# Last layer on TensorE: the aggregates of a pair issued ahead of the forms four pairs on, not behind them

## Chip, cores and metric

The kernel runs on one core of one Trainium2 chip. The metric is the device time of one execution in microseconds (us); less is better. TensorE is called PE, VectorE DVE, ScalarE ACT, GpSimd POOL and SyncE SP, as the profile does.

## What is computed

Four graph layers run one after the other on 3327 nodes with 64 features, and all use the same 3327 x 3327 matrix `adj`; a residual and a layer norm follow each. The change lies in the last one. It looks at every pair of nodes, takes the hyperbolic logarithm between them, weighs it by the matrix and sums over the neighbours:

```python
def _L3_gnn_ref(x, adj, weight, bias):
    deg = jnp.maximum(adj.sum(axis=1, keepdims=True), 1e-08)
    w = adj / deg
    log_ij = _logmap(x[:, None, :], x[None, :, :], c)
    agg = jnp.einsum('ij,ijc->ic', w, log_ij)
    transformed = agg @ weight + bias
    origin = jnp.zeros_like(transformed)
    return _expmap(origin, transformed, c)
x = _layernorm(x + _L3_gnn_ref(x, adj, L3_gnn_weight, L3_gnn_bias), axis=-1)
```

In the kernel, the weight of two nodes is a polynomial in a bilinear form of their features. So the layer is: forms (a matmul), a square and a product (elementwise), times the matrix (elementwise), and a sum over the neighbours (a matmul again).

## The kernel before

The 3327 nodes are padded to 26 blocks of 128. The last layer works through seven chunks of its output rows: chunks 0 to 5 have four blocks (512 columns), chunk 6 has the remaining two (256 columns). In each chunk it goes through 13 pairs of input blocks, so there are 91 pairs (`TOTAL6`). Pair 2.8 below is pair 8 of chunk 2; in the code it is q = 34, with `t, h, cnt = step6(q)` giving the chunk, the pair in it and the number of blocks. The code of the five engines is written by hand, each in its own order, and semaphores join them. Each engine takes its instructions in the order of the text.

What one pair goes through:

1. **Forms** on PE (`forms`, lines 841 to 855): two matmuls for each of its two blocks, lines 853 and 854, into a pair of PSUM banks. There are three such pairs of banks (`FORM_PAIRS`), so the forms of a pair wait until the pair three before it has been read by DVE (`s_rdy`, or `mul_v` where DVE does the whole pair).
2. **Square** on ACT (line 1078).
3. **Product** on DVE (line 1622). For pairs 2, 5, 8 and 11 of a chunk (`ON_VECTOR`) DVE also multiplies by the matrix (line 1628, two instructions).
4. **Times the matrix** on POOL for the other nine pairs of a chunk (line 609, two instructions a pair).
5. **Aggregates** on PE (`aggregate`, line 811): float32 matmuls that add the pair's two blocks into the chunk's bank. They wait for `mul_p` or `mul_v`, and count up `s_used`, after which a buffer of the ring of six (`S_PAIRS`) is free again.

The forms run ahead: `for q in range(AHEAD6): forms(q)` issues those of the first four pairs, and then each turn `near(q)` issues the forms of pair q + 4 (`AHEAD6` is 4) and the aggregates of pair q.

Three short pieces of the chunk before are placed between the two, by the pair's number in the chunk: at pair 3 `back6` (line 818: the sums turned back; waits for `e6`, ACT's copy), at pair 8 `turn6` (line 825, two transposes; waits for `z6`), at pair 10 `out6` (line 832, the weights; waits for `c6`, ACT's copy of what `turn6` gave).

`z6` comes from DVE: `gather6` (lines 1499 to 1525) is a generator of seven instructions, and DVE runs pieces of it behind its work on pairs 6, 7, 9 and 10 of the next chunk (line 1630). The last instruction, line 1523, and `z6` stand behind pair 10. ACT's copy of the transposes (`turned6`, line 1043) stands behind its square of pair 12, and DVE reads what `out6` gave (`read6`, line 1529) behind its work on pair 12. In chunk 5 DVE also runs the first part of the final maps and norms (`final_parts`, lines 1547 to 1573). After pair 6.12 PE has three more short pieces, and the rest of the program is a chain of ACT and DVE on the last two blocks. SP loads the matrix for the next chunk while a chunk is worked on.

Of the kernel before, what the change touches and what calls it, by code (L numbers as in the profile page):

```python
# [117 lines left out]
TOTAL6 = (FULL6 + 1) * PAIRS  # L118
FORM_PAIRS = 3
S_PAIRS = 6  # L120
AHEAD6 = 4
# [30 lines left out]
def gnn_kernel(nc, a_blocks, xt, x_nat, wx, early, consts, few, late, tri, out):  # L152
    with ExitStack() as ctx:
# [61 lines left out]
        fold1, fold2, l0w3, bt63 = words(at, 2 * D), words(at + 2 * D, 2 * D), words(at + 4 * D, D), words(at + 5 * D, D)  # L215

        yt_w = [max(cnt for _, cnt in CHUNKS[n::2]) * P for n in range(2)]
        yt = [words(REGION, yt_w[0]), words(REGION + yt_w[0], yt_w[1])]

# [341 lines left out]
        def step6(q):  # L561

            t, h = divmod(q, PAIRS)
            return t, h, STEP6 if t < FULL6 else REST6

        def form_pair(q, w):

            b = 2 + 2 * (q % FORM_PAIRS)
            return banks[:, b:b + 2, 0:w]

        def times_by_vector(q):

            t, h = divmod(q, PAIRS)
            return 2 * (t * len(ON_VECTOR) + sum(v < h for v in ON_VECTOR))

        def times_by_pool(q):
            return 2 * q - times_by_vector(q)
# [37 lines left out]
        def _(pe):  # L615
# [192 lines left out]
            def aggregate(bank, cnt, jb, s):  # L808

                side = jb % 2  # L810
                return pe.matmul(banks[side * D:(side + 1) * D, bank, 0:cnt * P], nf[:, jb, :], s[:, 0:cnt * P],  # L811
                                 start=(jb < 2), stop=(jb >= NB - 2))

            def back6(t, cnt, bank):
                pe.wait_ge(e6, t + 3)
                for i in range(cnt):
                    at = i * (D + 1)
                    last = pe.matmul(banks[:, bank, at:at + D + 1], ot[:, i * P:(i + 1) * P], const("unfold"),
                                     start=True, stop=True)
                last.then_inc(b6, 1)  # L820

            def turn6(t, cnt, bank):
                pe.wait_ge(z6, t + 1)
                for i in range(cnt // 2):
                    last = pe.transpose(banks[:, bank, i * P:(i + 1) * P], agg_flat[:, i * P:(i + 1) * P], ident)
                last.then_inc(t6, 1)

            def out6(t, cnt, bank):

                pe.wait_ge(c6, t + 1)  # L830
                for i in range(cnt // 2):
                    last = pe.matmul(banks[:, bank, i * P:(i + 1) * P], aggt[:, i * P:(i + 1) * P], lw3,
                                     start=True, stop=True)
                last.then_inc(o6, 1)

            def chunk_of(v, t, w):
                if isinstance(t, int):
                    return v[:, t * STEP6 * P:t * STEP6 * P + w]
                return v[:, 0:FULL6 * STEP6 * P].rearrange("p (t w) -> p t w", t=FULL6)[:, t, :]

            def forms(q):

                t, h, cnt = step6(q)
                w = cnt * P
                before = q - FORM_PAIRS
                if before >= 0:
                    if before % PAIRS in ON_VECTOR:
                        pe.wait_ge(mul_v, times_by_vector(before + 1))
                    else:
                        pe.wait_ge(s_rdy, before + 1)  # L850
                for u in range(2):
                    jb, o = 2 * h + u, form_pair(q, w)[:, u]
                    pe.matmul(o, ua[:, jb * P:(jb + 1) * P], chunk_of(va, t, w), start=True, stop=False)  # L853
                    last = pe.matmul(o, ub[:, jb * P:(jb + 1) * P], chunk_of(vb, t, w), start=False, stop=True)  # L854
                last.then_inc(f_done, 1)

            def near(q):
                t, h, cnt = step6(q)
                if q + AHEAD6 < TOTAL6:
                    forms(q + AHEAD6)  # L860
                if t:
                    if h == 3:
                        back6(t - 1, STEP6, (t - 1) % 2)
                    if h == 8:
                        turn6(t - 1, STEP6, (t - 1) % 2)
                    if h == 10:
                        out6(t - 1, STEP6, (t - 1) % 2)
                if h == 0 and t >= 2:
                    pe.wait_ge(y6, t - 1)
                if h in ON_VECTOR:  # L870
                    pe.wait_ge(mul_v, times_by_vector(q + 1))
                else:
                    pe.wait_ge(mul_p, times_by_pool(q + 1))
                for u in range(2):
                    last = aggregate(t % 2, cnt, 2 * h + u, st[q % S_PAIRS][:, u])
                last.then_inc(s_used, 1)

            with pe.If(fast != 0):

                for stage, copied in enumerate((ft_c, ft_v)):  # L880
                    pe.wait_ge(nat, stage + 1)
                    for n, (b0, (_, src, off, k, _)) in enumerate(turns5[stage]):
                        pe.wait_ge(copied, n + RING - 1)
                        for b in range(b0, min(b0 + 8, NB)):
                            last = pe.transpose(turned5(stage, n, k)[:, (b - b0) * P:(b - b0 + 1) * P],  # L885
                                                src[:, b, off:off + k], tri_sb[:, 1, :])
                        last.then_inc(ft_t, 1)
                pe.wait_ge(ft_c, RING + len(turns5[0]))
                pe.wait_ge(ft_v, RING + len(turns5[1]))
                for q in range(AHEAD6):  # L890
                    forms(q)
                for q in range(TOTAL6):
                    near(q)
                for stage in (back6, turn6, out6):
                    stage(FULL6, REST6, FULL6 % 2)
# [38 lines left out]
        def _(act):  # L934
# [150 lines left out]
            with act.If(fast != 0):  # L1085
                for n, (b0, (dst, _, _, k, factor)) in enumerate(turns5[0]):
                    w = min(8, NB - b0) * P
                    act.wait_ge(ft_t, n + 1)
                    act.mul(dst[:, b0 * P:b0 * P + w], turned5(0, n, k)[:, 0:w], factor).then_inc(ft_c, 1)
                early = final_acts(0)  # L1090
                for q in range(TOTAL6):
                    squares(q)
                    if q // PAIRS == FULL6 - 1 and q % PAIRS in (0, 2, 4):
                        next(early, None)
                act.wait_ge(s_used, TOTAL6)
                last_acts(FULL6 % 2)
# [37 lines left out]
        def _(dve):  # L1134
# [502 lines left out]
            with dve.If(fast != 0):  # L1637
# [27 lines left out]
                for n, (b0, (dst, _, _, k, factor)) in enumerate(turns5[1]):  # L1665
                    w = min(8, NB - b0) * P
                    dve.wait_ge(ft_t, len(turns5[0]) + n + 1)
                    dve.tensor_scalar(dst[:, b0 * P:b0 * P + w], turned5(1, n, k)[:, 0:w], factor, None, ALU.mult).then_inc(ft_v, 1)
# [159 lines left out]
```

## Time and profile before

| | us |
|---|---|
| median of 3 runs | 744.34 (740.22, 744.36, 744.34) |
| the profiled execution | 740.87 |
| its span, from the first to the last instruction | 739.1 |
| last layer, forms of pair 0.0 to aggregates of pair 6.12 | 524.2 to 714.5 |
| from there to the end | 24.6 |
| PE busy over the span | 646.0 (87%) |
| DVE busy over the span | 550.6 (74%) |

The times of the rows count from the start of the span. "Busy" is the time in which an engine executes; PE's ends are modelled, so matmuls in a row are best read by the distance of their starts.

### The profile page before, as it was taken

Reading aid. Unit: us, or ns where it says so; the run is one execution under the profiler, and the core shown is the slowest. Engines: PE = TensorE matmul, PEld = TensorE weight load, DVE = VectorE, ACT = ScalarE, POOL = GpSimd, SP = SyncE. Lnnn points to the kernel's source line nnn. Section 1 sums busy time; section 2 is a strip of 40 time slices with the busy share of each in tenths; the row PEclk is TensorE's granted clock in tenths of the full one; section 3 lists DMA queues with packets and bytes.
Section 4 is the critical chain, followed back from the end, with each engine's and each line's share of the span. In section 5 each row is a group of like instructions: output and inputs, shape, how many; then the busy total and the mean of one; then the engine's idle time right before and its main releaser. Section 6 shows DMA issues by size and latency. Waiting matters only on the chain.

```text
span 739.1 us, 10283 instructions
## 1 busy us (share of the span) xinstructions
PE 646.0 (87%) x3632; PEld 284.3 (38%) x3646; DVE 550.6 (74%) x1224; ACT 318.8 (43%) x380; POOL 148.0 (20%) x130
## 2 busy tenths in 40 slices
PE   4589989999979999799999999963899999997860
PEld 4334434444334444344544545432422323322230
DVE  0788988457966888876663694947778888889876
ACT  0000000256665445455523587613455555554452
POOL 0000000000000000000000000000488888876640
PEclk9999999999989999999999999975899999999985
DMA  8999995099963999339999949000009549543001
GB/s 300 403 403 403 406 405 210 23 395 408 410 246 106 410 409 411 137 114 379 410 404 390 371 171 410 10 6 0 1 5 366 205 173 362 223 175 158 0 1 49
DMA packets 68098, 182.38 MB, mean 247 GB/s; under 512 B 4683, under 2 KB 18955, under 8 KB 67979
## 3 DMA queue, kind: packets, MB, share of 16 engines
q1 hardware_dynamic: 51916, 170.17, 59.0%
q10 hardware_dynamic: 16128, 11.51, 4.7%
q8 instruction: 31, 0.51, 0.3%
q14 instruction: 23, 0.19, 0.1%
HBM read 169.31 MB, written 12.35 MB: 246 GB/s over the span
## 4 chain that ended last, share of the span: by engine, by line
PE 59%; DVE 26%; DMA 4%; issue 3%; SPq 3%; ACT 2%; POOL 1%; DVEq 0%; POOLq 0%; ACTq 0%
PE banks L638 23%; PE banks L811 10%; DVE work L1316 6%; PE banks L766 5%; PE banks L853 5%; PE banks L854 4%; DMA slots<-a_blocks 3%; SPq L443 3%; PE banks L774 3%; DVE work L1275 2%; DVE cst L1275 2%; DVE slots L1622 2%; PE banks L621 2%; PE banks L648 1%; PE banks L885 1%
## 5 line engine op out<-in xcount | busy, mean ns | idle before, releaser
L638 PE MATMUL banks<-slots,work 128*64 128x384 f32 (+1 forms) x1664 | 311.2, 525 | 7.5 <-POOLq L586 7.5
L609 POOL TENSOR_TENSOR slots<-slots 128x512 f32<-128x512 f32 (+1 forms) x126 | 147.8, 1203 | 565.5 <-DVE slots L1622 565.3
L638 PEld LDWEIGHTS banks<-slots,work 128*64 128x64 f32 x1664 | 115.4, 139 | 166.6 <-issue 152.5
L1316 DVE SCALAR_TENSOR_TENSOR work<-slots,work 128x384 uint8<-128x384 f32 (+1 forms) x206 | 121.6, 590 | 28.5 <-ACT cst L963 8.3
L1078 ACT ACTIVATE slots<-banks,cols 128x1024 f32<-128x1024 f32 (+1 forms) x91 | 95.6, 1053 | 88.2 <-PE banks L854 72.3
L811 PE MATMUL banks<-slots,work 128*64 128x512 f32 (+1 forms) x364 | 92.9, 591 | 1.4 <-POOL slots L609 1.4
L1622 DVE SCALAR_TENSOR_TENSOR slots<-slots,banks 128x1024 f32<-128x1024 f32 (+1 forms) x63 | 71.2, 1139 | 6.1 <-ACT slots L1078 5.3
L944 ACT COPY work<-banks 128x384 f32<-128x384 f32 (+1 forms) x32 | 16.2, 505 | 137.5 <-PE banks L638 133.1
L963 ACT ACTIVATE work<-work,cols 128x768 uint8<-128x768 uint8 (+1 forms) x60 | 59.2, 987 | 28.8 <-DVE work L1316 11.8
L854 PE MATMUL banks<-slots 80*128 80x512 bf16 (+1 forms) x182 | 66.4, 368 | 2.1 <-issue 1.1
L853 PE MATMUL banks<-slots 128*128 128x512 bf16 (+1 forms) x168 | 61.6, 371 | 6.5 <-DVE slots L1628 3.9
L996 ACT ACTIVATE slots<-slots,cols 128x768 uint16<-128x768 uint8 x54 | 47.2, 927 | 15.0 <-PE banks L774 15.0
L963 ACT ACTIVATE cst<-work,cols 128x768 uint8<-128x768 uint8 (+1 forms) x44 | 43.5, 988 | 19.5 <-DVE work L1316 10.0
L853 PEld LDWEIGHTS banks<-slots 128*128 128x128 bf16 x182 | 17.7, 97 | 85.3 <-issue 23.8
L766 PE MATMUL banks<-slots,work 128*128 128x416 bf16 x216 | 42.7, 340 | 1.7 <-DVE slots L1346 1.7
L1622 DVE SCALAR_TENSOR_TENSOR banks<-slots,banks 128x1024 f32<-128x1024 f32 (+1 forms) x28 | 32.3, 1153 | 12.5 <-ACT slots L1078 10.9
L1628 DVE TENSOR_TENSOR slots<-banks,slots 128x512 f32<-128x512 f32 (+1 forms) x56 | 34.0, 649 | 3.3 <-DVE banks L1622 0.5
L811 PEld LDWEIGHTS banks<-slots,work 128*64 128x64 f32 x364 | 18.3, 135 | 32.6 <-issue 23.4
L947 ACT ACTIVATE small<-small 128x3 f32<-128x3 f32 (+4 forms) x20 | 4.1, 207 | 57.4 <-DVEq L1210 44.9
L766 PEld LDWEIGHTS banks<-slots,work 128*128 128x128 bf16 x216 | 19.0, 98 | 23.2 <-issue 9.2
L648 PE MATMUL banks<-work 128*128 128x128 f32 (+1 forms) x156 | 23.4, 288 | 4.7 <-ACT work L944 4.6
L648 PEld LDWEIGHTS banks<-work 128*128 128x128 f32 x156 | 19.2, 191 | 20.6 <-issue 11.8
(187 smaller groups left out, 607.7 us busy)
## 6 DMA issues: line engine op xcount, KB each, us to landing
slots<-a_blocks SPq DMA_DIRECT2D x73, 1664.0 KB, 19.9
slots<-a_blocks SPq DMA_DIRECT2D x4, 6656.0 KB, 20.7
codes<-work ACTq DMA_DIRECT2D x45, 96.0 KB, 5.9
slots<-codes SPq DMA_DIRECT2D x6, 672.0 KB, 11.0
slots<-codes SPq DMA_DIRECT2D x6, 624.0 KB, 12.8
slots<-a_blocks SPq DMA_DIRECT2D x1, 3328.0 KB, 11.1
codes<-cst ACTq DMA_DIRECT2D x33, 96.0 KB, 5.6
codes<-work ACTq DMA_DIRECT2D x15, 128.0 KB, 5.5
```

What stands on the lines that cost most here:

```text
L609: pool.tensor_tensor(s, s, a6(t % 2, 2 * h + u, cnt), ALU.mult).then_inc(mul_p, 1)
L638: last = pe.matmul(banks[side * D:(side + 1) * D, c % 2, 0:cnt * P], operand[:, order[at], :], a_slot[:, s0:s0 + cnt, order[at], :], start ...
L648: last = pe.matmul(banks[:, 2 + c % 2, i * w:(i + 1) * w], yt[c % 2][:, i * P:(i + 1) * P], turn, start=True, stop=True)
L766: pe.matmul(banks[:, bank, 0:QUARTER], split_of(NB - t)[:, 0, 0:2 * D], wt[u % WEIGHT_RING][:, n * QUARTER:(n + 1) * QUARTER], start=(t == ...
L811: return pe.matmul(banks[side * D:(side + 1) * D, bank, 0:cnt * P], nf[:, jb, :], s[:, 0:cnt * P], start=(jb < 2), stop=(jb >= NB - 2))
L853: pe.matmul(o, ua[:, jb * P:(jb + 1) * P], chunk_of(va, t, w), start=True, stop=False)
L854: last = pe.matmul(o, ub[:, jb * P:(jb + 1) * P], chunk_of(vb, t, w), start=False, stop=True)
L963: act.activation(stage[to][:, 0:2 * w], counts[pair % 3][:, 0:2 * w], ACT.Relu, bias=cols[:, 3:4], scale=-1.0).then_inc(cv, 1)
L996: act.activation(to[:, 0:6 * P].rearrange("p (c w) -> p c w", c=2), code_narrow[e][:, 0:2, at, :], ACT.Relu, bias=cols[:, 11:12] if t else ...
L1078: act.activation(sq[q % 2][:, :, 0:w], form_pair(q, w), ACT.Square, bias=cols[:, 10:11]).then_inc(q_done, 1)
L1316: dve.scalar_tensor_tensor(split(counts[pair % 3][:, u * w:(u + 1) * w], cnt), a_slot[:, s0:s0 + cnt, NB - 1 - (2 * i + u), :], 0.0, split ...
L1622: dve.scalar_tensor_tensor(f if by_vector else s[:, :, 0:w], sq[q % 2][:, :, 0:w], FAR, f, ALU.add, ALU.mult)\
```

## The change

In `near`, the two lines that issue the forms of pair q + 4 move from the start of the turn to its end, behind the aggregates of pair q and behind `back6`, `turn6` or `out6` in the turns that have one. Nothing else changes; the instructions, their waits and the order on DVE, ACT, POOL and SP are the same.

```diff
             def near(q):
                 t, h, cnt = step6(q)
-                if q + AHEAD6 < TOTAL6:
-                    forms(q + AHEAD6)
                 if t:
                     if h == 3:
                         back6(t - 1, STEP6, (t - 1) % 2)
@@ -874,6 +872,8 @@
                 for u in range(2):
                     last = aggregate(t % 2, cnt, 2 * h + u, st[q % S_PAIRS][:, u])
                 last.then_inc(s_used, 1)
+                if q + AHEAD6 < TOTAL6:
+                    forms(q + AHEAD6)
```

On PE at the start of the layer, before: the forms of five pairs stand ahead of the first aggregates. L853 and L854 are forms (four rows a pair), L811 is an aggregate, `weight_pairs_before_a` is `s_rdy`, `times_a_pool` is `mul_p` and `times_a_vector` is `mul_v`.

```order
L853 MATMUL banks<-slots 128x512 [waits weight_pairs_before_a]
L854 MATMUL banks<-slots 128x512
L853 MATMUL banks<-slots 128x512
L854 MATMUL banks<-slots 128x512
L853 MATMUL banks<-slots 128x512 [waits weight_pairs_before_a]
L854 MATMUL banks<-slots 128x512
L853 MATMUL banks<-slots 128x512
L854 MATMUL banks<-slots 128x512
L811 MATMUL banks<-slots,work 64x512 [waits times_a_pool]
L811 MATMUL banks<-slots,work 64x512
```

These are the forms of pairs 0.3 and 0.4 and the aggregates of 0.0. The same place on PE with the change:

```order
L853 MATMUL banks<-slots 128x512 [waits weight_pairs_before_a]
L854 MATMUL banks<-slots 128x512
L853 MATMUL banks<-slots 128x512
L854 MATMUL banks<-slots 128x512
L811 MATMUL banks<-slots,work 64x512 [waits times_a_pool]
L811 MATMUL banks<-slots,work 64x512
L853 MATMUL banks<-slots 128x512 [waits weight_pairs_before_a]
L854 MATMUL banks<-slots 128x512
L853 MATMUL banks<-slots 128x512
L854 MATMUL banks<-slots 128x512
```

The aggregates of 0.0 now stand between the forms of 0.3 and those of 0.4. The second place is PE at pair 8 of a chunk, around `turn6` (L825; `ball_agg_ready` is `z6`), before:

```order
L853 MATMUL banks<-slots 128x512 [waits weight_pairs_before_a]
L854 MATMUL banks<-slots 128x512
L853 MATMUL banks<-slots 128x512
L854 MATMUL banks<-slots 128x512
L825 MATMUL banks<-cst,work 128x128 [waits ball_agg_ready]
L825 MATMUL banks<-cst,work 128x128
L811 MATMUL banks<-slots,work 64x512 [waits times_a_vector]
L811 MATMUL banks<-slots,work 64x512
```

The forms ahead of L825 are those of pair 12. The same place on PE with the change:

```order
L853 MATMUL banks<-slots 128x512 [waits times_a_vector]
L854 MATMUL banks<-slots 128x512
L853 MATMUL banks<-slots 128x512
L854 MATMUL banks<-slots 128x512
L825 MATMUL banks<-cst,work 128x128 [waits ball_agg_ready]
L825 MATMUL banks<-cst,work 128x128
L811 MATMUL banks<-slots,work 64x512 [waits times_a_vector]
L811 MATMUL banks<-slots,work 64x512
L853 MATMUL banks<-slots 128x512 [waits weight_pairs_before_a]
L854 MATMUL banks<-slots 128x512
```

Now the forms ahead of L825 are those of pair 11, and those of pair 12 stand behind the aggregates of pair 8.

## Rows read from the trace of the kernel before

**Rows 1.** The page: engines, and PE, DVE and granted clock in 40 slices.
```profile
PE 646.0 (87%) x3632; PEld 284.3 (38%) x3646; DVE 550.6 (74%) x1224; ACT 318.8 (43%) x380; POOL 148.0 (20%) x130
...
PE   4589989999979999799999999963899999997860
...
DVE  0788988457966888876663694947778888889876
```
**Rows 2.** Windows: chunks 0 (its end) to 6; busy us (instructions) per engine, clock.
```profile
540.00:562.70 22.70, 22.54 (x93) 6.07 (x92) 18.44 (x20) 12.80 (x13) 20.00 (x17) 1.00 0.40 149
...
590.00:617.40 27.40, 27.18 (x119) 8.61 (x120) 23.01 (x30) 15.22 (x15) 22.07 (x19) 1.00 0.65 251
...
672.00:692.00 20.00, 14.91 (x60) 4.53 (x58) 19.16 (x38) 7.89 (x8) 13.26 (x11) 0.91 0.02 5
```
**Rows 3.** Timeline of PE in chunk 2: start, us, line, shape, count.
```profile
591.88 0.39 PE L853 MATMUL banks<-slots 128*128 128x512 bf16 x1
...
597.84 0.39 PE L853 MATMUL banks<-slots 128*128 128x512 bf16 x1
...
598.81 1.08 PE L811 MATMUL banks<-slots,work 128*64 128x512 f32 x4
599.82 0.39 PE L853 MATMUL banks<-slots 128*128 128x512 bf16 x1
600.05 0.82 PE L854 MATMUL banks<-slots 80*128 80x512 bf16 x2
600.71 0.38 PE L825 MATMUL banks<-cst,work 128*128 128x128 f32 x2
601.02 1.08 PE L811 MATMUL banks<-slots,work 128*64 128x512 f32 x4
```
**Rows 4.** Timelines of ACT and DVE beside it, pairs 2.8 to 2.11.
```profile
592.96 1.11 ACT L1078 ACTIVATE slots<-banks,cols 128x1024 f32<-128x1024 f32 x1 [1.71 <-PE banks L854]
...
594.16 1.23 DVE L1622 SCALAR_TENSOR_TENSOR banks<-slots,banks 128x1024 f32<-128x1024 f32 x1 [0.77 <-ACT slots L1078]
595.49 1.29 DVE L1628 TENSOR_TENSOR slots<-banks,slots 128x512 f32<-128x512 f32 x2
596.70 1.21 DVE L1622 SCALAR_TENSOR_TENSOR slots<-slots,banks 128x1024 f32<-128x1024 f32 x1
597.83 0.42 DVE L1519 TENSOR_TENSOR work<-banks,small 128x256 f32<-128x256 f32 x1
598.28 0.43 DVE L1521 TENSOR_TENSOR banks<-work,banks 128x256 f32<-128x256 f32 x1
598.75 1.22 DVE L1622 SCALAR_TENSOR_TENSOR slots<-slots,banks 128x1024 f32<-128x1024 f32 x1
599.88 0.41 DVE L1523 TENSOR_TENSOR work<-work,banks 128x256 f32<-128x256 f32 x1
```
**Rows 5.** Timeline of DVE: the wait for `out6` after pair 2.12.
```profile
605.54 0.42 DVE L1529 TENSOR_TENSOR work<-banks,work 128x256 f32<-128x256 f32 x1 [1.28 <-PE banks L832]
```
**Rows 6.** Timelines of PE and POOL, pairs 0.1 to 1.1.
```profile
532.89 1.08 PE L811 MATMUL banks<-slots,work 128*64 128x512 f32 x4 [0.21 <-POOL slots L609]
...
549.89 7.44 POOL L609 TENSOR_TENSOR slots<-slots 128x512 f32<-128x512 f32 x6 [1.00 <-DVE slots L1622]
...
558.72 1.08 PE L811 MATMUL banks<-slots,work 128*64 128x512 f32 x4
```
**Rows 7.** Timelines of PE and DVE at the end of chunk 5.
```profile
689.19 0.39 PE L853 MATMUL banks<-slots 128*128 128x512 bf16 x1
...
691.04 0.44 PE L825 MATMUL banks<-cst,work 128*128 128x128 f32 x2 [0.81 <-DVEq L1524]
691.41 1.08 PE L811 MATMUL banks<-slots,work 128*64 128x512 f32 x4
...
690.52 0.41 DVE L1523 TENSOR_TENSOR work<-work,banks 128x256 f32<-128x256 f32 x1
...
693.68 1.21 DVE L1622 SCALAR_TENSOR_TENSOR slots<-slots,banks 128x1024 f32<-128x1024 f32 x1
```
**Rows 8.** Timelines of DVE and PE in chunk 6: pair 6.8, line 1523, pair 6.12.
```profile
705.92 0.69 DVE L1622 SCALAR_TENSOR_TENSOR banks<-slots,banks 128x512 f32<-128x512 f32 x1
...
709.51 0.41 DVE L1523 TENSOR_TENSOR work<-work,banks 128x256 f32<-128x256 f32 x1
...
713.84 0.65 PE L811 MATMUL banks<-slots,work 128*64 128x256 f32 x4 [0.69 <-POOL slots L609]
```
**Rows 9.** Windows of PE alone (busy, granted clock, DMA, GB/s), and a pause at full clock.
```profile
28.00:30.00 2.00, 0.21 (x3) 1.00 1.03 404
683.00:686.00 3.00, 0.50 (x3) 0.93 0.00 0
686.00:689.00 3.00, 3.00 (x8) 0.50 0.00 0
...
29.79 0.93 PE L668 MATMUL banks<-work,tri_sb 128*128 128x128 bf16 x7 [2.46 <-DVE work L1278]
...
687.42 1.84 PE L811 MATMUL banks<-slots,work 128*64 128x512 f32 x4
```

## Prediction
> **What bounds the kernel now.** I read the page first: PE is busy for 87% of the span and DVE for 74%, and in the slices of the last layer, the last third, PE stands at 9 almost throughout [rows 1]. Then the table of windows by chunk. In chunk 2 PE is busy 27.18 of 27.40 us, DVE 23.01 and POOL 22.07; chunk 0 looks the same (22.54 of 22.70), and so do chunks 1, 3 and most of 4. Only in chunk 5 does it turn round: DVE 19.16 of 20.00, PE 14.91 [rows 2]. So for about five chunks the pace of the layer is PE's own work, and whatever makes PE wait there is lost one for one. Then the timeline of PE in one chunk: forms take 0.97 us (597.84 to 598.81), aggregates 1.01 (598.81 to 599.82), a turn 1.98, with no gap [rows 3]. The reader is to see that the time of a turn is exactly the sum of its matmuls.
>
> **What the change is.** No instruction is added. On PE the row was forms 4, aggregates 0, forms 5, aggregates 1; it becomes aggregates 0, forms 4, aggregates 1, forms 5. Forms and aggregates still alternate, so this is the same row with one pair less of lead: between the forms of a pair and its aggregates there were four turns less the forms' own place, now three. DVE, ACT, POOL and SP keep their order. What it costs is therefore what was hidden in that turn of lead (1.98 us), and it has to be asked of each wait on PE whether it had 1.98 us to spare. I take them in turn.
>
> The forms wait for DVE's work three pairs back. The distance from forms to forms doesn't change: 0.
>
> `back6` (pair 3) waits for ACT's copy behind its square of pair 4. With the change there are still two and a half turns, 5.0 us, from the forms of pair 4 to it, against about 1.1 from forms to square [rows 3, 4], a square of 1.11 and the copy: 0. `out6` (pair 10) comes 2.9 us after the start of the forms of pair 12 and needs 1.08 + 1.11 + some 0.4 for the copy, 2.6: just in time, 0. It comes sooner for DVE, which waits 1.28 us for it in each chunk [rows 5]; that wait goes, but DVE isn't what sets the pace there, so it is no gain by itself.
>
> **The wait of `turn6`.** This is the main term. `z6` is given behind DVE's work on pair 10. The forms of pair 2.8 start at 591.88, the square at 592.96, DVE's product at 594.16, and from there DVE works without a pause: two products with the matrix, pair 2.9, two steps of the gather, pair 2.10, and line 1523 from 599.88 to 600.29 [rows 3, 4]. So `z6` comes 8.41 us after the start of the forms of 2.8. Before, `turn6` stands four turns and a set of forms behind them, at 600.71: it was missed by 0.4 us only. With the change it stands three turns and a set of forms behind, at 597.84 + 0.89 = 598.73. It will wait, and the aggregates and the forms behind it too. How long a turn then takes is shown where `turn6` waits already: line 1523 ends at 690.93, the aggregates start at 691.41, 0.48 later [rows 7]. So here they start at 600.29 + 0.48 = 600.77, where without a wait they would at 597.84 + 1.20 = 599.04 (1.20 is forms and `turn6` together, 599.82 to 601.02 [rows 3]). The loss is 1.73 us, in each of chunks 1 to 4: **6.9 us**. Its bounds: DVE may reach pair 10 sooner, if the wait that goes [rows 5] is passed on. The shortest chain from the forms of pair 10 to `z6` is 1.08 + 1.11 + 1.22 + 0.41 = 3.8 us, and `turn6` stands 2 x 0.97 + 1.01 = 2.95 behind those forms, so at least 0.9 stays: 3.6 us in four chunks. Upwards, a full turn, 1.98: 7.9 us. I take 6.9, since rows 4 show DVE busy from pair 8 on, so that its chain hangs on the forms of pair 8 and not on the wait that goes.
>
> **POOL.** It has two pairs in a row to do, and around a chunk's border three, in 7.44 us [rows 6], while PE needs them in two and three turns. In the chunks with a `turn6` that waits, the aggregates of pair 1 come late enough. Chunk 0 has none. There the aggregates of 0.1 end at 533.90 as before (POOL sets them [rows 6]), but the forms of 0.5 start only then. From forms to product is 2.3 us and from there through the two products with the matrix 2.6 (594.16 - 591.88, 596.70 - 594.16 [rows 3, 4]): DVE comes to 0.6 at 538.8, POOL has done 0.6 and 0.7 at 538.8 + 1.3 + 4.96 (two thirds of 7.44) = 545.0, the aggregates of 0.7 end at 546.1, and the forms of 0.11 start there. By the same steps DVE comes to 0.12 at 551.0, POOL starts at 552.2 and has done 1.1 at 559.6; before, its aggregates started at 558.72 [rows 6]. **0.85 us**; with bounds of 0 (POOL's own rate is under PE's) and 1.98.
>
> **Chunk 5 and the end.** In chunk 5 DVE sets the pace and PE has room, so the late forms cost nothing until pair 5.12. Before, its forms stand ahead of `turn6` (689.19) [rows 7]. Now they are behind `turn6` and the aggregates of 5.8, at 691.41 + 1.01 = 692.42. From forms to product at least 2.25 us: DVE starts 5.12 at 694.7 and not at 693.68, 1.0 later. In chunk 6 forms of 256 columns take about 0.6; there PE runs without a gap up to `turn6`. Counting on from 692.42 (aggregates of 1.01 four times, of 0.56 after it, forms 0.6, `out6` 0.45, `back6` 0.84, POOL's 5.12 and 6.0 in between) the forms of 6.8 start at 706.05, and DVE's product of it at 707.5, where it was 705.92: 1.6 later [rows 8]. So line 1523 comes 1.6 later, ending at 711.5. The forms of 6.12 now stand behind it: aggregates of 6.8 at 712.0, forms at 712.55, square at 713.2, product at 713.95, POOL from 714.7 for 1.5, aggregates of 6.12 at 716.2, before 713.84 [rows 8]: **2.4 us**. Bounds: 1.0, the shift of 5.12 alone, and 3.5, two full turns of the small size more. What follows is a chain of DVE and ACT, shifted as a whole.
>
> **Sum.** 6.9 + 0.85 + 2.4 = 10.2 us on the profiled execution, 740.87: 751.0 us. The median of the runs is 744.34, 3.5 higher, with one run at 740.22; on it the sum gives 754.5. The changed kernel may be measured at either level, so I give 753.0. By the ends of the terms the loss is between 3.6 + 0 + 1.0 = 4.6 and 7.9 + 2.0 + 3.5 = 13.4: 745.5 to 757.7 over both levels.
>
> **The clock, row against rule.** PE paused 2.46 us ahead of 29.79 and was at full clock around it; after the window 683 to 686, with 0.50 us busy of 3.00, the next three are granted 0.50 (1.2 GHz instead of 2.4), and aggregates take 1.77 (687.42 to 689.19) instead of 1.01 [rows 7, 9]. The new pauses are 1.7 us between full turns, so by the rows the clock stays. The Trainium skill (TensorE: Matmul & The Clock Gate, Part 1: The HAM clock gate) says that the throttled state is the default and that activity releases it, which speaks against a change that puts pauses into a full PE. By that the sum would be rival B's.
>
> **Rivals.** *A: smaller loss.* DVE gets back its 1.28 us a chunk, all later steps of the gather come sooner, and `turn6` waits only the 0.9 us of the shortest chain. 3.6 + 0.85 + 1.5 = 6.0 us, 746.9 (750.3 on the median), within 1%. For it: the wait is real [rows 5]. Against it: it lies behind pair 12, and pair 8 is four turns of PE further on. *B: the clock falls too.* Three us at half clock lose 1.5 [rows 9]; once in each of chunks 1 to 4 that is 6 us on top of 10.2: 757.1, or 760.5 on the median. Against it: the pause of 2.46 us. *C: not slower.* If DVE set the pace of the layer, the removal of its wait for `out6` in five chunks, 1.28 each, would take up to 6.4 us off, 734.5; it decides if `turn6` waits less than 0.3 us. For it: DVE is busy 19.16 of 20 us in chunk 5. Against it: in chunks 1 to 4 DVE is idle for over 4 of 27.4 us and PE for 0.2 [rows 2]. *D: nothing.* The lead of four was more than needed everywhere and the order makes no difference: 744.3. Against it: the 0.4 us by which `turn6` was met.
>
> **How the numbers follow.** Forecast (a wait of `turn6` between 1.4 and 2.0 us in four chunks) 0.65; A 0.15; B 0.11; C 0.03; D 0.06. About 1%, 7.4 us, is what a measurement of this kernel can tell from no change. Slower by over 1%: the forecast but for a small part, and B: 0.74. Within 1%: A, D and the rest, 0.23. Faster: 0.03. The range is 746 to 760: the ends of the terms over both levels, with most of A below and B above.
>
> **What would show it.** In the changed profile: PE waiting at line 825 for DVE's queue (line 1524), five or six times, about 1.7 us each in chunks 1 to 4; the chunks 28.9 to 29.1 us from `back6` to `back6`, where they were 27.3; DVE's wait at line 1529 down from 1.28 to under 0.4; aggregates of 1.1 some 0.85 later; the stretch from line 811's last to the end unchanged at 25.2 us; the clock at 1.00 in chunks 1 to 4. The prediction is wrong if `turn6` waits under 1 us, if PE waits as long for POOL at line 811 as at `turn6`, or if clock windows at 0.50 appear in chunks 1 to 4.

## The result and the profile after

The changed kernel takes 756.07 us (median; 754.48 to 757.34), against 744.34 before. The ratio is 1.0169, 95% interval 1.0132 to 1.0207: slower by 1.7%. The profiled execution took 754.48 us against 740.87, its span is 752.7 us.

The page after, parts 1 and 2; to be read beside [rows 1]. PE's and DVE's work is the same within 2 us, so the 13.6 us of the span are almost all waiting.

```profile
span 752.7 us, 10283 instructions
...
PE 647.8 (86%) x3632; PEld 283.6 (38%) x3646; DVE 552.6 (73%) x1224; ACT 318.8 (42%) x380; POOL 147.8 (20%) x130
...
PEclk9999999999989999999999999956999999999795
```

The table of windows after, in stretches of the new length of a chunk (29 us); columns as in [rows 2]. PE is now busy 27.26 of 29.00 us, where it was 27.18 of 27.40. The work of a chunk is what it was; PE's idle time in it is 1.74 us instead of 0.22, at full clock. A whole chunk, counted on DVE from line 1529 to the next line 1529, takes 29.07 us instead of 27.33.

```profile
563.00:592.00 29.00, 26.99 (x116) 8.38 (x119) 23.23 (x30) 15.19 (x15) 21.60 (x19) 1.00 0.63 241
592.00:621.00 29.00, 27.26 (x119) 8.39 (x119) 23.14 (x30) 15.22 (x15) 21.88 (x19) 1.00 0.61 235
```

What PE waited for between 530 and 672 us, longest first (us in total, times, longest one). In the changed kernel:

```profile
PE banks L825 <- DVEq L1524: 6.1, 4, 1.5
PE banks L811 <- POOL slots L609: 2.4, 3, 1.6
PE banks L854 <- issue: 1.0, 6, 0.2
```

And in the kernel before, where line 825 isn't among them:

```profile
PE banks L853 <- DVE slots L1628: 1.4, 1, 1.4
PE banks L854 <- issue: 1.0, 6, 0.2
PE banks L811 <- POOL slots L609: 0.7, 2, 0.5
```

The place itself in chunk 2, timeline of PE after; it answers to [rows 3]. The forms of pair 2.11 start at 601.75, `turn6` waits 1.53 us, and the aggregates of 2.8 follow at 604.69: 2.94 us behind the start of the forms, where forms and `turn6` together take 1.20. The loss is 1.74.

```profile
601.75 0.39 PE L853 MATMUL banks<-slots 128*128 128x512 bf16 x1
601.97 0.82 PE L854 MATMUL banks<-slots 80*128 80x512 bf16 x2
604.32 0.44 PE L825 MATMUL banks<-cst,work 128*128 128x128 f32 x2 [1.53 <-DVEq L1524]
604.69 1.08 PE L811 MATMUL banks<-slots,work 128*64 128x512 f32 x4
```

The timeline of DVE beside it; it answers to [rows 4]. From the product of 2.8 to the end of line 1523 it is 6.13 us as before, without a pause: DVE does the same in the same time, only PE asks for it a turn sooner.

```profile
598.07 1.23 DVE L1622 SCALAR_TENSOR_TENSOR banks<-slots,banks 128x1024 f32<-128x1024 f32 x1 [0.48 <-ACT slots L1078]
...
602.65 1.22 DVE L1622 SCALAR_TENSOR_TENSOR slots<-slots,banks 128x1024 f32<-128x1024 f32 x1
603.79 0.41 DVE L1523 TENSOR_TENSOR work<-work,banks 128x256 f32<-128x256 f32 x1
```

At the border of chunks 0 and 1, POOL and PE after (compare [rows 6]): three pairs on POOL from 551.41, and PE waits for the last.

```profile
551.41 7.43 POOL L609 TENSOR_TENSOR slots<-slots 128x512 f32<-128x512 f32 x6 [1.17 <-DVE slots L1622]
...
558.90 1.08 PE L811 MATMUL banks<-slots,work 128*64 128x512 f32 x4 [0.41 <-POOL slots L609]
```

**Where the time came from.** Two executions are best compared from the layer's start. The table gives, for every kernel of this study, how much later than in the kernel before (us) an instruction starts, both counted from ACT's first square of the layer (line 1078, pair 0.0). Columns: aggregates (line 811) of pairs 0.7, 1.1, 4.12; products (line 1622) of 5.0, 5.2, 5.11, 5.12, 6.8; aggregates of 6.12.

```
kernel                0.7    1.1   4.12 |  5.0    5.2   5.11   5.12    6.8 |  6.12
changed              0.15   0.80   7.77   8.13   9.59   9.59  12.55  13.60   14.36
e1 chunk 0           1.26   2.20   2.20   2.19   2.20   2.20   2.20   2.20    2.19
e2 chunks 0 to 4     0.16   0.81   7.79   8.14   9.61   9.61   9.61   9.60    9.60
e3 chunks 5, 6       0.01   0.00   0.01   0.01   0.01   0.00   2.55   3.31    4.88
e4 turn6 at 9        0.16   0.80   2.07   2.68   3.43   3.43   3.43   4.03    4.02
e5 root early        1.26   1.91   8.89   9.25   9.48   9.48  12.41  13.16   13.93
e6 lead two less     3.54   6.36  41.95  44.75  45.82  52.60  52.60  54.91   59.13
e7 out6 at 9        -0.01  -0.01  -0.01  -1.38  -0.64  -0.63  -0.63   0.94    0.94
e8 filled            1.26   1.90   8.87   9.23  10.70  10.71  11.67  12.43   13.20
e9 two on before     0.00   0.00  -0.01  -1.38  -0.63  -0.63  -0.63  -0.63   -0.63
e10 turn6 and root   1.26   1.91   3.21   3.82   4.57   4.57   4.57   5.17    5.17
```

So the changed kernel loses 0.80 in chunk 0; 6.97 in chunks 1 to 4 (the shift of the aggregates of pair 1 goes 0.80, 2.54, 4.28, 6.02 from chunk to chunk, and 7.77 at 4.12, 1.74 each time); 0.36 up to DVE's product of 5.0; another 1.46 on DVE between 5.0 and 5.2; 2.96 at 5.12; and 1.8 in chunk 6. These are 14.36 us; 0.6 of them come back because the layer itself starts sooner in this execution (ACT's first square at 524.65 instead of 525.27), on which the change has no bearing, and the stretch behind the last aggregates is 0.1 shorter. So the spans differ by 13.6. In e1, e5, e8 and e10 the execution that was profiled has PE at half clock for some 3 us in chunk 0, which adds 1.1 to 1.4 to all their columns; their differences between columns are free of it. e6 has this stretch, too.

The 1.46 us are in the next two timelines, of the changed kernel, at the start of chunk 5. DVE first:

```profile
670.63 1.22 DVE L1622 SCALAR_TENSOR_TENSOR slots<-slots,banks 128x1024 f32<-128x1024 f32 x1 [0.21 <-ACT slots L1078]
672.59 1.02 DVE L1552 TENSOR_SCALAR small<-small 128x16 f32<-128x16 f32 x1 [0.74 <-ACT small L1053]
673.65 0.25 DVE L1553 RECIPROCAL small<-small 128x16 f32<-128x16 f32 x1
673.93 0.91 DVE L1554 TENSOR_TENSOR small<-small 128x16 f32<-128x16 f32 x1
674.88 1.23 DVE L1622 SCALAR_TENSOR_TENSOR banks<-slots,banks 128x1024 f32<-128x1024 f32 x1
```

and ACT, with POOL's instruction that ran then:

```profile
671.34 1.11 ACT L1078 ACTIVATE slots<-banks,cols 128x1024 f32<-128x1024 f32 x1 [0.87 <-PE banks L854]
672.35 0.21 ACT L1053 ACTIVATE small<-small 128x16 f32<-128x16 f32 x1
...
672.30 1.28 POOL L609 TENSOR_TENSOR slots<-slots 128x512 f32<-128x512 f32 x1
```

ACT takes the root (line 1053) only behind its square of pair 5.2, whose forms come later now, so DVE waits 0.74. Then its line 1552, on 16 columns, takes 1.02 us and ends at 673.61, 0.03 behind POOL's instruction (673.58). Together that is 1.59 us; the loss is 1.46, as DVE had caught up 0.14 between 5.0 and 5.1. Before, DVE didn't wait, and the same instruction took 0.17. POOL was in an instruction then, too, but only for another 0.02 us:

```profile
664.40 0.17 DVE L1552 TENSOR_SCALAR small<-small 128x16 f32<-128x16 f32 x1
...
663.14 1.27 POOL L609 TENSOR_TENSOR slots<-slots 128x512 f32<-128x512 f32 x1
```

The end of chunk 5 after, PE and then DVE; it answers to [rows 7]. The forms of 5.12 (702.54) stand behind `turn6` and the aggregates of 5.8, which take 1.91 us (700.63 to 702.54) instead of 1.01, and DVE waits 2.88 for them.

```profile
700.01 0.69 PE L825 MATMUL banks<-cst,work 128*128 128x128 f32 x2 [4.02 <-DVEq L1524]
700.63 1.98 PE L811 MATMUL banks<-slots,work 128*64 128x512 f32 x4
702.54 0.61 PE L853 MATMUL banks<-slots 128*128 128x512 bf16 x1
...
705.62 1.22 DVE L1622 SCALAR_TENSOR_TENSOR slots<-slots,banks 128x1024 f32<-128x1024 f32 x1 [2.88 <-ACT slots L1078]
```

The reason for the 1.91 is in the windows of PE (busy, granted clock): half clock for some ten us. In the four us before the clock fell PE was busy for 1.97. In the kernel before it was at half clock for about three us [rows 9].

```profile
691.00:695.00 4.00, 1.97 (x9) 1.00 0.00 0
695.00:700.00 5.00, 0.82 (x2) 0.51 0.00 0
700.00:705.00 5.00, 4.99 (x12) 0.50 0.00 0
705.00:710.00 5.00, 5.00 (x30) 0.97 0.00 0
```

### The profile page after: what moved, and what is told of

It reads as the page before. It is cut to its first block, busy times and chain, and to the rows that moved or that the text cites. A ratio compares the mean times of both kernels' runs of the same rounds, so it can differ in the third digit from the quotient of the medians.

```text
span 752.7 us, 10283 instructions
## 1 busy us (share of the span) xinstructions
PE 647.8 (86%) x3632; PEld 283.6 (38%) x3646; DVE 552.6 (73%) x1224; ACT 318.8 (42%) x380; POOL 147.8 (20%) x130
## 4 chain that ended last, share of the span: by engine, by line
PE 53%; DVE 29%; issue 4%; DMA 4%; ACT 3%; SPq 3%; POOL 2%; DVEq 0%; POOLq 0%; ACTq 0%
PE banks L638 22%; PE banks L811 7%; DVE work L1316 6%; PE banks L766 5%; DMA slots<-a_blocks 3%; PE banks L853 3%; PE banks L854 3%; SPq L443 3%; DVE slots L1622 3%; PE banks L774 3%; POOL slots L609 2%; DVE cst L1275 2%; DVE work L1275 2%; DVE banks L1622 2%; PE banks L621 2%
## 5 line engine op out<-in xcount | busy, mean ns | idle before, releaser
L1078 ACT ACTIVATE slots<-banks,cols 128x1024 f32<-128x1024 f32 (+1 forms) x91 | 95.7, 1053 | 105.4 <-PE banks L854 96.8
L811 PE MATMUL banks<-slots,work 128*64 128x512 f32 (+1 forms) x364 | 93.8, 595 | 6.3 <-POOL slots L609 6.1
L854 PE MATMUL banks<-slots 80*128 80x512 bf16 (+1 forms) x182 | 66.6, 369 | 2.3 <-issue 1.3
L853 PE MATMUL banks<-slots 128*128 128x512 bf16 (+1 forms) x168 | 61.6, 371 | 2.5 <-DVE slots L1628 1.7
L853 PEld LDWEIGHTS banks<-slots 128*128 128x128 bf16 x182 | 17.8, 98 | 81.5 <-issue 38.5
L811 PEld LDWEIGHTS banks<-slots,work 128*64 128x64 f32 x364 | 18.3, 136 | 38.4 <-issue 20.8
```

The lines of the kernel that those rows point to most:

```text
L1078: act.activation(sq[q % 2][:, :, 0:w], form_pair(q, w), ACT.Square, bias=cols[:, 10:11]).then_inc(q_done, 1)
```

## Experiments

**e1, e2, e3: the change in some chunks only.** One edit, with a condition for the chunk:

```diff
                 t, h, cnt = step6(q)
+                behind = t == 0
+                if not behind and q + AHEAD6 < TOTAL6:
+                    forms(q + AHEAD6)
...
                 last.then_inc(s_used, 1)
-                if q + AHEAD6 < TOTAL6:
+                if behind and q + AHEAD6 < TOTAL6:
                     forms(q + AHEAD6)
```

In e1 the condition is `t == 0`:

> Only chunk 0 has the new order, all others the order of before. Theory (a lead of one pair less; what it costs is each wait on PE that had less than 1.98 us to spare): only POOL's term is left, the aggregates of pair 1.1 start 0.8 us later than before and stay so; time 0.8 us over before, within what can be told from no change. Rival (the lead was more than needed): the aggregates of 1.1 start where they did, 0.0.

Ratio to before 1.002 (0.9999 to 1.0041). Between the aggregates of 1.1 and of 6.12 nothing more is lost (2.20, 2.19), but its profile has the half clock in chunk 0, so the 0.8 can't be read from this run by itself; it stands in the changed kernel, e2 and e4 (0.80, 0.81, 0.80). In e2 it is `t < 5`:

> New order in chunks 0 to 4, the order of before in 5 and 6. Theory: POOL's 0.8 us and four waits of turn6 of 1.74 us: DVE reaches pair 5.0 about 7.7 us later than before, and the end is 7.8 us later (about +1.05%). If the end of the program alone were to blame, it would be near 0; if a fall of the clock were the cause, the windows of chunks 1 to 4 would show 0.50.

Ratio 1.0142 (1.0097 to 1.0187). 4.12 is at 7.79, as expected, with the clock at 1.00; but the end is at 9.60, as the 1.46 us at 5.2 are in this run, too, though chunk 5 has the order of before. The forms of 5.2 are issued in the turn of 4.11, and that is late here. In e3 it is `t >= 5`:

> New order in chunks 5 and 6 only. Theory: nothing up to pair 5.0, then what the changed kernel loses behind it: 1.5 us where DVE waits for ACT's root, which stands behind the square of 5.2, then the forms of 5.12 behind turn6 (1.1 us, and 1.8 more if PE's clock is at half there, as in the changed kernel) and 1.4 to 1.8 us in chunk 6: 4.0 to 6.0 us in all. Rival (the loss of the end is passed on from the waits in chunks 1 to 4): under 1 us.

Ratio 1.0057 (1.0029 to 1.0085); 4.88 at the end. The end loses its part with nothing lost before it, so the rival falls. But the 1.5 at 5.2 that I expected here are not (0.01): they belong to the turns of chunk 4. The parts add roughly: e2's 9.60 and e3's 4.88 are 14.48, the changed kernel has 14.36. That they agree so well is in part chance, as PE's half clock falls elsewhere in e3: about three us of it around 5.12, where the loss is 2.55 and not 2.96, and again over the last aggregates (granted clock 0.51 from 716 to 719 us), where the changed kernel has it full.

**e4: `turn6` a turn later.** The changed order, one number different:

```diff
-                    if h == 8:
+                    if h == 9:
                         turn6(t - 1, STEP6, (t - 1) % 2)
```

> The changed kernel with turn6 in the turn of pair 9 and not of pair 8, so that it stands as far behind the forms of pair 8 as before; aggregates and forms keep the changed order. Theory: PE's wait at line 825 in chunks 1 to 4 falls from 1.5 (a loss of 1.74) to under 0.3 us; in its place PE waits some 0.45 us a chunk for POOL at the aggregates of pair 1; DVE reaches pair 5.0 about 2.5 to 3 us later than before instead of 7.7; the end gains 1.1 to 2.9 too. Time 748 to 750. Rival (the lead itself, by way of POOL, costs most): a gain under 2 us on the changed kernel's 756.

747.8 us, ratio 1.0068 (1.0042 to 1.0094). PE no longer waits at line 825 in chunks 1 to 4. The waits of PE between 530 and 672 us and, in chunk 2, PE's row at `turn6`:

```profile
PE banks L811 <- POOL slots L609: 3.7, 7, 1.6
...
603.49 0.38 PE L854 MATMUL banks<-slots 80*128 80x512 bf16 x1
603.70 0.38 PE L825 MATMUL banks<-cst,work 128*128 128x128 f32 x2
604.02 1.08 PE L811 MATMUL banks<-slots,work 128*64 128x512 f32 x4
```

4.12 goes from 7.77 to 2.07, and 5.12 loses nothing, since its forms are ahead of `turn6` again. What is left up to chunk 4 is POOL: 0.80 in chunk 0 and 0.43, 0.42 and 0.42 at the aggregates of 2.1, 3.1 and 4.1 (shifts 1.23, 1.65, 2.07). The wait of `turn6` had covered these. The other 1.95 of the 4.02 come behind it: 0.61 up to 5.0, 0.75 up to 5.2 and 0.59 in chunk 6.

**e5: the root one pair sooner.**

```diff
-                    if q // PAIRS == FULL6 - 1 and q % PAIRS in (0, 2, 4):
+                    if q // PAIRS == FULL6 - 1 and q % PAIRS in (0, 1, 3):
```

> The changed kernel with the first two small steps of the final maps on ACT one pair sooner (the root of ACT behind the square of 5.1, not behind that of 5.2). Theory: the 1.46 us that DVE loses between its products of 5.0 and 5.2 are its wait for that root, which ACT only takes behind the square of 5.2, whose forms come one turn later now; the loss falls to under 0.8 us there and the end comes about as much sooner, 0.7 to 1.5 us. Rival (the loss there comes from POOL's port or from the square buffers): it stays at 1.4 to 1.5.

From 5.0 to 5.2 the loss is 0.23 instead of 1.46. The measured time, ratio 1.0174 (1.0132 to 1.0217), can't show one us. The wait for the root was a good half of the 1.46, and it is gone. The rest is line 1552 beside POOL: 0.62 us here, where it meets a later part of POOL's instruction. I hadn't expected that part, and how much of it the edit saves depends on where POOL happens to be.

**e6: the dose doubled.** The changed order with the lead cut once more (the second line keeps ACT's copy where it was):

```diff
-AHEAD6 = 4
+AHEAD6 = 3
...
-                if t and h == AHEAD6:
+                if t and h == 4:
```

> The changed order with the lead cut by one pair more (the forms of pair q + 3 behind the aggregates of q). Theory: the loop forms, square, product, two pairs on POOL, aggregates (12.1 us from the forms of pair 5 on) now has to fit five turns and not six, 2.42 us a turn where PE's own work is 1.98, in every chunk up to 4, and turn6 waits another 2 us: chunk 0 loses 5 to 6 us, chunks 1 to 4 5.5 to 8 each, the end 4 to 7. About 40 us over before, 775 to 795. Rival (the loss is due to the place of turn6 alone and grows by its wait only): 4 x 2 us more than the changed kernel, 764.

800.68 us, ratio 1.0791 (1.0748 to 1.0833). 1.1 is at 6.36 and 4.12 at 41.95: 6.4 in chunk 0, 8.9 on average in chunks 1 to 4, and 17.2 from there to the end. All are over what I expected (5 to 6, 5.5 to 8, 4 to 7), and so is the time (775 to 795). The direction bears the theory out: a smaller lead costs through several waits at once, and the rival's 764 falls. From 530 to 690 us PE waits 18.2 us for POOL at the aggregates, 8.7 at `turn6` and 4.4 at `out6`, which I hadn't counted. Why it is so much more isn't shown in full; part is the clock, which is at half for a part of two of the three windows of 30 us from 560 to 650, as in this one:

```profile
560.00:590.00 30.00, 24.43 (x95) 6.92 (x97) 18.98 (x25) 12.52 (x12) 20.16 (x17) 0.94 0.60 228
```

**e7: `out6` a turn sooner in the kernel before.**

```diff
-                    if h == 10:
+                    if h == 9:
                         out6(t - 1, STEP6, (t - 1) % 2)
```

> The kernel before with out6 in the turn of pair 9, not 10 (nothing of the change). Theory: PE doesn't notice; DVE's wait of 1.28 us for out6 goes in every chunk, and it is worth nothing in chunks 1 to 4, where PE sets the pace, but 0.8 to 1.3 us at the border of chunks 4 and 5, behind which DVE sets it. DVE reaches 5.0 and the end comes 0.8 to 1.3 us sooner than before. Rival (the wait is covered there too): 0.0.

Ratio 1.0005 (0.9981 to 1.0029). At 5.0 DVE is 1.38 sooner, and in chunks 1 to 4 PE's aggregates move by 0.01 at most: the wait of [rows 5] was worth nothing there, as the prediction had it. Only 0.63 of it lives past 5.2. The end, which I expected sooner, is 0.94 later: 1.57 are lost behind 5.12. Where they go is shown under e9.

**e8: PE kept busy ahead of its wait.** The changed kernel, with the forms of pairs 5.9, 5.10 and 5.11 computed once, once and three times more:

```diff
+                    for _ in range({(5, 9): 1, (5, 10): 1, (5, 11): 3}.get((t, h), 0)):
+                        pe.matmul(o, ua[:, jb * P:(jb + 1) * P], chunk_of(va, t, w), start=True, stop=False)
+                        pe.matmul(o, ub[:, jb * P:(jb + 1) * P], chunk_of(vb, t, w), start=False, stop=True)
                     pe.matmul(o, ua[:, jb * P:(jb + 1) * P], chunk_of(va, t, w), start=True, stop=False)
```

> The changed kernel, but the forms of pairs 5.9, 5.10 and 5.11 are computed twice, twice and four times over, with the same result, to keep PE busy ahead of its wait at turn6 in chunk 5. Theory: of the 2.96 us that DVE loses at pair 5.12 some 1.8 are PE at half clock (10.2 us of it in the changed kernel, 3.4 before), and with the pauses filled the clock stays at full there: 5.12 is lost 1.0 to 1.3 us, and the end comes 1.5 to 2.0 us sooner than in the changed kernel. Rival (half clock costs nothing there, the order of forms and turn6 is all): the loss at 5.12 stays at 2.9.

The windows of PE in the same stretch are at full clock, and line 825 and the aggregates behind it are at their usual pace (705.07 to 706.08, 1.01 us; line 856 is the forms' line in this kernel):

```profile
695.00:700.00 5.00, 4.24 (x19) 1.00 0.00 0
700.00:705.00 5.00, 3.22 (x16) 1.00 0.00 0
...
705.07 1.08 PE L811 MATMUL banks<-slots,work 128*64 128x512 f32 x4
706.08 0.39 PE L856 MATMUL banks<-slots 128*128 128x512 bf16 x1
```

From 5.11 to 5.12 the loss is 0.96 instead of 2.96. So 1.0 is the order and 2.0 the clock. Chunk 6 then loses 1.52. The time, ratio 1.0183 (1.0136 to 1.0229), doesn't show it, and the profiled executions themselves differ: with the same order there, e5 has some seven us at half clock and loses 2.93, e3 some three and loses 2.55. So what the clock costs at this place in an unprofiled execution stays open.

**e9: two edits on the kernel before**, `h == (9 if t < FULL6 else 10)` for `out6` and e5's edit, nothing of the change:

> The kernel before (nothing of the change) with out6 in the turn of pair 9 in chunks 1 to 5 only, and ACT's root one pair sooner. Theory: the 1.38 us by which DVE came sooner to 5.0 with out6 at 9 alone are kept past 5.2 (there 0.74 of them went to the root) and into chunk 6 (there the piece at 9 cost 1.6): DVE reaches 5.12 and PE the aggregates of 6.12 1.2 to 1.4 us sooner than before. In the time that is 0.2%, which the measurement may not tell from nothing. Rival (what comes sooner on DVE in chunk 5 waits for POOL or PE again): under 0.5 us.

741.56 us against 743.66, ratio 0.9977 (0.9960 to 0.9995): 0.2% faster than the kernel before. By the trace 0.63 us are left at the end of the layer. Of the 1.38, 0.75 are lost between 5.0 and 5.2 in spite of the early root: line 1552 takes 0.99 us there.

Nothing is given back in chunk 6, but the theory for that was wrong. PE's order is that of e7 up to pair 6.9, and e7 had lost its 1.57 long before, by pair 6.2 (DVE's products of 6.0, 6.1 and 6.2 are at -0.62, 0.72 and 0.94 there, and at -0.91, -0.85 and -0.63 here). The two executions differ in where PE's half clock falls. In e7 it covers the aggregates of 5.8 behind `turn6`, and the forms of chunk 6 behind them come late:

```profile
694.00:697.00 3.00, 3.00 (x10) 0.51 0.00 0
...
694.31 1.98 PE L811 MATMUL banks<-slots,work 128*64 128x512 f32 x4
```

In e9 it falls a few us sooner, on the forms of 5.11 and the aggregates of 5.7, and is over when the same aggregates come. There it costs DVE nothing: the products of 5.11 and 5.12 are at -0.63 in both.

```profile
687.00:690.00 3.00, 2.82 (x8) 0.53 0.00 0
...
693.00 1.08 PE L811 MATMUL banks<-slots,work 128*64 128x512 f32 x4
```

**e10: the changed order with e4's and e5's edits.**

> The changed kernel with both edits: turn6 in the turn of pair 9, ACT's root one pair sooner. Theory: the terms add. DVE is 2.7 us later than before at 5.0 (POOL), and stays so at 5.2 and 5.12 where turn6 at 9 alone gave 3.4; the aggregates of 6.12 come 3.2 to 3.5 us later than before. Rival (one edit has taken the other's gain): 4.0.

745.99 us, ratio 1.0049 (1.0022 to 1.0076). The 0.75 from 5.0 to 5.2 are there with the early root (3.82 to 4.57), as they were in e4 without it. So my theory for this place was only half right: with the root in time, line 1552 is still held, and its 0.81 over the 0.17 of before is about what is lost:

```profile
668.05 0.98 DVE L1552 TENSOR_SCALAR small<-small 128x16 f32<-128x16 f32 x1
```

The end is at 4.06 once the 1.11 of chunk 0 are taken off, where e4 has 4.02: I expected 3.2 to 3.5, and the rival had 4.0. Beside e4's edit the early root is worth nothing in these traces.

## Why the prediction came out as it did

The forecast was 10.2 us more, 753.0, and slower by over 1%. It measured slower by 1.7%, and the profiled executions differ by 13.6. The point is 3 us under the result, and both lie in the range. That is in part luck: the ends of the terms added up to at most 13.4, which the 13.6 pass, and the range held because it was laid over both levels of the kernel before, 740.87 and 744.34. Of the signs that were named, these came: 29.07 us for a chunk, no wait at line 1529 over 0.1 in chunks 1 to 4, aggregates of 1.1 0.80 later, 25.1 us behind the last aggregates, the clock at 1.00 in chunks 1 to 4.

- *The wait of `turn6`.* 1.73 us a chunk was forecast and 1.74 measured, four times. e4 removed it with one number, and e2 showed it without the rest of the change. The lower bound (0.9, DVE's saved wait passed on) didn't come about: the chain hangs on the forms of pair 8, as argued, and e7 shows that DVE's wait moved nothing on PE.
- *POOL.* 0.85 forecast, 0.80 measured. That POOL would take the place of `turn6`'s wait if that went is what e4 found, 0.42 a chunk; the prediction had named the cover, not its price.
- *The forms' own wait, `back6`, `out6`: nothing.* In chunks 1 to 4 PE waited for none of them, and DVE's wait at line 1529 went there (to 0.07 us at most).
- *"The late forms cost nothing until pair 5.12": this step failed.* It looked at PE's room and DVE's row, not at the small steps that ACT has between its squares. The root behind the square of 5.2 came too late for DVE, 0.74 us, and that moved DVE's line 1552 onto an instruction of POOL, another 0.85 (1.02 against 0.17). Together 1.46, less what had been won back before. That the wait for the root was one part is shown by e5; that POOL is the other part is read from the traces, as no run took POOL's work away.
- *The end.* 2.4 forecast, 4.8 measured, which is over the bound of 3.5, so this term was mis-sized. At 5.12 it was 1.0 for the order, as e8 has it (0.96), and 2.0 for the clock, which the prediction had looked for in chunks 1 to 4 and not here, where PE's wait is 4 us long and others stand ahead of it. Chunk 6 lost 1.8, where 1.4 was counted. With the clock kept full, in e8, the two parts are 0.96 and 1.52, together 2.5: the steps of the order were right, and the clock was the term put at nothing.
- *Rivals.* A (a smaller loss), C (DVE sets the pace, not slower) and D (nothing) fell with the four waits. B had the right mechanism in the wrong place: the clock was full in chunks 1 to 4 and half at the end of chunk 5. The Trainium skill (TensorE: Matmul & The Clock Gate, Part 1: The HAM clock gate) has activity release the throttle; here the clock is back at 0.97 and then 1.00 behind a window in which PE was busy 4.99 of 5.00 us, and e8 kept it up with work.

## What to carry to other kernels

When a step moves in the order of an engine that is never idle, write down for each wait behind it how late its signal came before; a wait that was met by 0.4 us turned a move of one turn (1.98 us) into a loss of 1.74 us, in every pass. Ask it not only of the engine that was changed but also of the small steps that its partners have in between. And when a long wait goes, look for the shorter one that it covered. Before a microsecond is put down to an edit, see in both traces where PE's clock is at half.

## What the hardware showed that I hadn't expected

An instruction of DVE on 128 x 16 elements, line 1552, took between 0.17 and 1.08 us. In the nine traces in which it took 0.56 or more it started inside an instruction of POOL and ended 0.03 us behind it, whenever it had started. In the three in which it took 0.17 (before, e1, e3) POOL's instruction had at most 0.02 us left. So the kernel before had the short time by a narrow margin, and every run whose timing ahead of it was another lost it. The reciprocal next to it, line 1553, took 0.25 beside POOL's next one. The Trainium skill (SBUF — State Buffer, SBUF: two separate sides) says that DVE and POOL share a pair of ports that one instruction, POOL's or one of certain kinds of DVE's (two SBUF inputs, or a two-port mode), holds to its end while the other is blocked; the trace agrees for lines 1552 and 1554 (0.91 us, and 0.97 in the kernel before), and not all small instructions are caught.

Where PE's half clock falls in chunk 5 differed between profiled executions and moved the end by more than some of the edits did: e7 and e9, with the same order of PE there, part by 1.6 us.

In five of the eight profiled executions with the new order in chunk 0 (e1, e5, e6, e8, e10) PE was at half clock for some 3 us near the layer's start, at a cost of 1.1 us by the aggregates of 0.7 in four of them (1.26 against 0.15); in the four with the order of before (before, e3, e7, e9) it wasn't. Whether the change makes it likelier stays open with so few.
